# Convolution in two passes (three images, then one), and routed rows scattered from two row buffers without a copy

### What is the reference?

```python
qkv = conv1x1(ln_c(x), w_qkv)                      # 128 -> 384 channels
agg = conv1x1(conv5x5_depthwise(qkv, w_dw), w_pw, groups=48)
q, k, v = relu(...), relu(...), ...                # 32 heads of 8: 16 of qkv, 16 of agg
kv = einsum("bhnd,bhne->bhde", k, v_with_ones)
out = einsum("bhnd,bhde->bhne", q, kv)
out = out[..., :-1] / (out[..., -1:] + 1e-15)
x = x + bn(conv1x1(out, w_proj))
t = to_tokens(x)                                   # 4 x 4096 tokens of 128
probs = softmax(ln_t(t) @ gate_w + gate_b)
top_probs, top_idx = top_k(probs, 2)               # normalised to 1
t = t + sum over the 2 experts e: p_e * ((silu(h @ w1[e]) * (h @ w2[e])) @ w3[e]),  h = ln_t(t)
```

### What was edited?

The first halves of images 0, 1 and 2 run first, then a convolution pass over these three, then their second halves. After them come image 3's first half, a second convolution pass over image 3 alone, and its second half. Image 2's routing is done inside image 3's first half. The second pass loads the weights of all 48 groups again. The copy of rows is gone: an image's rows are normalised into one of two buffers, by the parity of its number, and scattered from there. VectorE writes the destination and gate of the first half into the rows; GpSimd writes those of the second half a quarter at a time, after that quarter's first scatter has landed. An image's rows now wait for the scatter of the image two before. The updated x is kept in place instead of passing through a separate buffer. Memory is laid out anew for this, and VectorE zeroes the borders of image 3's qkv. The core of the diff:

```diff
+SETS = (0, B - 1), (B - 1, B)
...
+        def all_sent(b, i):
+
+            return sm(f"scattered{b % 2}{i}"), (b // 2 + 1) * TOP * (NT // SGRP) * 16
...
+            def load_group(s, g, u):
+                first, past = SETS[s]
                 for dx in range(2):
 
                     sp.dma_start(band[:, u, dx * 8 * BW:(dx + 1) * 8 * BW], window_rows(g, dx)).then_inc(sm(f"group_in{u}"), 16)
-                sp.dma_start(patch[:, u], conv_in[bass.ds(g * DIM, DIM)].rearrange("i s n -> s i n"))\
+                sp.dma_start(patches[s][:, u], conv_in[bass.ds(g * DIM, DIM), :, first * OG:past * OG].rearrange("i s n -> s i n"))\
                     .then_inc(sm(f"group_in{u}"), 16)
-
...
+            def store_group(s, g, u):
+                first, past = SETS[s]
+                sp.wait_ge(sm("aggr_act"), s * GROUPS + g + 1 + RING)
+                sp.wait_ge(sm("aggr_dve"), s * GROUPS + g + 1 + RING)
+                dst = conv_out[bass.ds(g * DIM, DIM), :, first * AG:past * AG].rearrange("o s n -> s o n")
+                sp.dma_start(dst, sums[s][:, u]).then_inc(sm(f"aggr_stored{u}"), 16)
+
+            def convolve_sp(s):
+                first, past = SETS[s]
+                done = s * GROUPS // RING
+
+                sp.wait_ge(sm("windows_stored"), 16)
+                sp.wait_ge(sm("conv_in_stored"), 16 * 3 * (past + 1))
+
+                sp.wait_ge(sm("kv_done0"), past * batches(0))
+                sp.wait_ge(sm("qr_ready"), past * NB)
+                if s == 0:
+                    sp.wait_ge(sm("ln_turned"), B * NB)
+                    sp.wait_ge(sm("x1_filled"), B * NPOS)
+                else:
+                    sp.wait_ge(sm("qkv_done"), B * QKV)
+                    sp.wait_ge(sm("routed"), B - 1)
                 for u in range(RING):
-                    sp.wait_ge(sm("conv_done1"), it * RING + u + 1)
-                    load_group(it * RING + u + RING, u)
-                    store_group(it * RING + u, u)
...
-
+                    load_group(s, u, u)
+
+                with sp.Fori(0, GROUPS // RING - 1) as it:
+                    for u in range(RING):
+                        sp.wait_ge(sm("conv_done"), s * GROUPS + it * RING + u + 1)
+                        load_group(s, it * RING + u + RING, u)
+                        store_group(s, it * RING + u, u)
...
-            def keep(b):
-
-                pause(sp, sm("x1_added1"), b * NB + NB)
-                sp.dma_start(x1[:, bass.ds(b * TOK, TOK)], xs).then_inc(sm("x1_kept"), 16)
-
-            def send(b):
-
-                pause(sp, sm("rows_ready"), b * NB + NB)
-                pause(sp, sm("rows_free"), b + 1)
-                sp.dma_start(sendbuf[:, :, 0:C], rowbuf[:, :, 0:C]).then_inc(sm("rows_copied"), 16)
-
...
+            convolve_sp(0)
+            pause(sp, sm("num_done1"), (B - 1) * UNITS)
+            store_conv_in(B - 1)
+            convolve_sp(1)
...
-            def set_meta(b, k):
-                nc.gpsimd.tensor_copy(sendbuf[:, :, C].bitcast(I32), meta[:, k, 0].bitcast(I32)).then_inc(sm("meta_set"), 1)
-                nc.gpsimd.tensor_copy(sendbuf[:, :, C + 1], meta[:, k, 1]).then_inc(sm("meta_set"), 1)
-                pause(pool, sm("meta_set"), (b * TOP + k + 1) * 2)
-
-            def send(k, t):
-                nc.gpsimd.indirect_dma_start(rows_dram[:, :], bass.IndirectOffsetOnAxis(ap=slot[:, k, t:t + 1], axis=0),
-                                             sendbuf[:, t], None).then_inc(sm("scattered"), 16)
-
-            def sent(b, k):
-                pause(pool, sm("scattered"), (b * TOP + k + 1) * NT * 16)
-
-            with pool.Fori(0, B - 1) as b:
-                pause(pool, sm("rows_copied"), b * 16 + 16)
+            per = NT // SGRP
+
+            def set_meta(b, i):
+                tiles = slice(i * per, (i + 1) * per)
+                pause(pool, sm(f"scattered{b % 2}{i}"), (b // 2 * TOP + 1) * per * 16)
+                nc.gpsimd.tensor_copy(tokrows[:, b % 2, tiles, C].bitcast(I32), meta[:, b % 2, 1, 0, tiles].bitcast(I32))\
+                    .then_inc(sm("meta_set"), 1)
+                nc.gpsimd.tensor_copy(tokrows[:, b % 2, tiles, C + 1], meta[:, b % 2, 1, 1, tiles]).then_inc(sm("meta_set"), 1)
+                pause(pool, sm("meta_set"), (b * SGRP + i + 1) * 2)
+
+            def send(b, k, t):
+                if k and t % per == 0:
+                    set_meta(b, t // per)
+                nc.gpsimd.indirect_dma_start(rows_dram[:, :], bass.IndirectOffsetOnAxis(ap=slot[:, b % 2, k, t:t + 1], axis=0),
+                                             tokrows[:, b % 2, t], None).then_inc(sm(f"scattered{b % 2}{t // per}"), 16)
+
+            for b in range(B - 1):
                 pause(pool, sm("routed"), b + 1)
                 for k in range(TOP):
-                    set_meta(b, k)
                     for t in range(NT):
-                        send(k, t)
-                    sent(b, k)
-                pool.sem_inc(sm("rows_free"), 1)
...
+                        grid = patches[s][:, u].rearrange("p (b y x) -> p b y x", b=past - first, y=GO)
+                        for im in range(0, past - first, 2):
+                            wide = min(2, past - first - im)
+                            for t in range(4):
+                                dy, dx = t // 2, t % 2
+                                last = nc.tensor.matmul(
+                                    ps[:, 2 * u + im // 2, 0:wide * AG], band[:, u, (2 * dx + dy) * PT * BW:(2 * dx + dy + 1) * PT * BW],
+                                    grid[:, im:im + wide, dy:dy + GA, dx:dx + GA], start=(t == 0), stop=(t == 3))
...
+            convolve_pe(0)
+            for b in range(B - 1):
+                second_half_pe(b, b - 1 if b else None)
+            first_half_pe(B - 1, None, lambda: ranks(B - 2))
+            convolve_pe(1)
+            second_half_pe(B - 1, None)
...
                 def normalise(n):
                     act.wait_ge(sm("nmr_ready"), b * NB + n + 1)
                     if n == 0:
-                        after(act, "rows_copied", b * 16)
+                        act.wait_ge(sm("x1_filled"), B * NPOS)
+                        for i in range(SGRP if b >= 2 else 0):
+                            pause(act, *all_sent(b - 2, i))
...
-                    dve.wait_ge(sm("rows_free"), b + 1)
-                    nc.vector.tensor_copy(slot[:, :, :], slotf[:, :, :])
-                    nc.vector.tensor_copy(meta[:, 0, 0].bitcast(I32), dest[:])
+                    dve.wait_ge(sm("rows_ready"), b * NB + NB)
+                    for i in range(SGRP if b >= 2 else 0):
+                        dve.wait_ge(*all_sent(b - 2, i))
+                    own = meta[:, b % 2]
+                    nc.vector.tensor_copy(slot[:, b % 2], slotf[:, :, :])
+                    nc.vector.tensor_copy(tokrows[:, b % 2, :, C].bitcast(I32), dest[:])
```

More of the change, by code:

```diff
@@ L38 @@
 XRING, YRING, HRING = 8, 4, 4
+RING = 4
+SGRP = 4
 PAIRS = TILES // 2
@@ L134, in build @@
         bd = bd[:, 0]
-        oc = oc0, qr[:, 0:2]
+        meta, at = region(at, 2 * TOP, 2, NT)
+        meta = meta.rearrange("p (r k) m t -> p r k m t", r=2)
+        slot, at = region(at, 2, TOP * NT)
+        slot = slot.rearrange("p r t -> p (r t)").bitcast(I32).rearrange("p (r k t) -> p r k t", r=2, k=TOP)
+        cnt, at = region(at, 5, E)
+        cnt_i = cnt[:, 4].bitcast(I32)
+        tile_no, at = region(at, 1, TG)
+        tile_no = tile_no[:, 0]
+        oc, t0 = region(att0, 2, BT)
+        xin, t0 = region(0, TOK)
+        assert t0 <= xn0
+        qkv_flat, t0 = region(big0, 3, KB * 128)
+        assert t0 <= big0 + 3 * TOK + RING * 2 * 8 * BW
+        qkv = qkv_flat[:, :, 0:NPOS * OG].rearrange("p j (s n) -> p j s n", s=NPOS)
         wrow, t0 = region(att0, 3, 128)
@@ L175, in build @@
[L175 to L186, removed]
+        agg, t0 = region(big0, 3, NPOS, AG)
+        band, t0 = region(t0, RING, 2 * 8 * BW)
@@ new lines, in build @@
+        patches, sums = [], []
+        for s, at_s in ((0, 0), (1, xn0)):
+            n_img = SETS[s][1] - SETS[s][0]
+            patch, t0 = region(at_s, RING, n_img * OG)
+            aggr, t0 = region(t0, RING, n_img * AG)
+            patches.append(patch)
+            sums.append(aggr)
+        assert t0 <= big0
+        tnt = tok
+        tables = []
+        for at_t, past_t in ((qr_end - NB * BT, qr_end), (xn0, big0)):
+            lg, t0 = region(at_t, NT, E)
+            ha, t0 = region(t0, NT, E)
+            hb, t0 = region(t0, NT, E)
+            pick0, t0 = region(t0, NT, E)
+            pick1, t0 = region(t0, NT, E)
+            best, t0 = region(t0, 2, NT)
+            order, t0 = region(t0, 2, NT)
+            gap, t0 = region(t0, 1, NT)
+            den, t0 = region(t0, 1, NT)
+            gate, t0 = region(t0, 2, NT)
+            assert t0 <= past_t
+            tables.append((lg, ha, hb, (pick0, pick1), best, order, gap, den, gate))
@@ L412, in _ @@
-            keep(B - 1)
+            def store_group(s, g, u):
```

(127 more changed lines are left out.)

194 lines of the change are left out of this document (62 added, 132 removed).

### What does the profiler show before the change?

One profiled execution on the slowest core, in us unless ns is written; L12 is line 12 of the kernel. 1 busy time (PEld: TensorE's weight loads), 2 busy tenths in 40 slices (PEclk: granted clock), 3 DMA queues, 4 the chain that ended last, 5 costly groups with the idle time before them and its releaser, 6 DMA issues.

```text
span 1690.4 us, 29064 instructions
## 1 busy us (share of the span) xinstructions
PE 1325.3 (78%) x7417; PEld 978.8 (58%) x7418; DVE 672.2 (40%) x1892; ACT 602.0 (36%) x1295; POOL 583.3 (35%) x632
## 2 busy tenths in 40 slices
PE   2777868698999999997775784618888889999943
PEld 2373646464444444466654573407877879999922
DVE  3354554634000001015554653543333334444465
ACT  3344444542000000035352442405454545666500
POOL 3222020000000000000167565666777776666600
PEclk9998999999999999998797876858999999999955
DMA  5891515045777777774541723634332333333288
GB/s 56 139 321 50 168 50 168 0 145 138 197 200 201 201 205 199 205 248 146 156 144 49 235 92 86 205 106 114 105 88 86 88 88 89 89 84 84 66 294 302
DMA packets 217005, 240.40 MB, mean 142 GB/s; under 512 B 55545, under 2 KB 193455, under 8 KB 215038
## 3 DMA queue, kind: packets, MB, share of 16 engines
q1 hardware_dynamic: 200062, 206.00, 43.4%
q0 software_dynamic: 16896, 33.86, 6.0%
HBM read 120.70 MB, written 107.94 MB: 135 GB/s over the span
## 4 chain that ended last, share of the span: by engine, by line
PE 50%; POOL 15%; issue 11%; DMA 10%; DVE 6%; ACT 4%; SPq 3%; DVEq 0%; POOLq 0%; ACTq 0%
PE ps L809 20%; POOL rows_dram L552 12%; PE ps L900 9%; PE ps L788 4%; PE ps L910 4%; POOL expert_out L572 2%; PE ps L699 2%; PE ps L730 2%; DMA arena<-expert_out 2%; DMA expert_out<-arena 2%; DMA rows_dram<-arena 2%; DMA arena<-in_x_dram 2%; ACT arena L648 2%; PE ps L714 2%; SPq L332 1%
## 5 line engine op out<-in xcount | busy, mean ns | idle before, releaser
L809 PE MATMUL ps<-arena 128*128 128x512 f32 x768 | 330.4, 592 | 1.2 <-DVE x L1157 1.2
L572 POOL DMA_INDIRECT expert_out<-arena x272 | 268.1, 986 | 113.6 <-issue 90.8
L552 POOL DMA_INDIRECT rows_dram<-arena x256 | 252.7, 987 | 85.2 <-issue 78.5
L900 PE MATMUL ps<-arena 128*128 128x128 f32 x2176 | 269.3, 278 | 0.0
L900 PEld LDWEIGHTS ps<-arena 128*128 128x128 f32 x2176 | 255.8, 193 | 1.4 <-issue 0.5
L809 PEld LDWEIGHTS ps<-arena 128*128 128x128 f32 x768 | 145.2, 189 | 186.4 <-issue 186.4
L547 POOL COPY arena<-arena 128x32 int32<-128x32 int32 x8 | 2.2, 279 | 632.8 <-DVE arena L1342 581.0
L1098 ACT COPY arena<-arena 128x512 f32 x272 | 168.2, 618 | 82.5 <-issue 54.9
L1428 DVE TENSOR_TENSOR arena<-arena,ps 128x512 f32<-128x512 f32 x136 | 93.6, 688 | 244.5 <-ACT arena L1093 235.1
L714 PE MATMUL ps<-arena 128*128 128x144 f32 x512 | 93.2, 312 | 94.3 <-DVE arena L1148 89.7
L714 PEld LDWEIGHTS ps<-arena 128*128 128x128 f32 x512 | 79.5, 205 | 130.2 <-DVE arena L1148 100.0
(11 more groups left out here) (160 smaller groups left out, 1657.8 us busy)
## 6 DMA issues: line engine op xcount, KB each, us to landing
conv_in<-arena SPq DMA_DIRECT2D x12, 2312.0 KB, 19.3
arena<-conv_in SPq DMA_DIRECT2D x48, 578.0 KB
conv_out<-arena SPq DMA_DIRECT2D x48, 512.0 KB, 7.0
arena<-conv_out SPq DMA_DIRECT2D x12, 2048.0 KB, 11.5
arena<-rows_dram SPq DMA_DIRECT2D x272, 65.0 KB, 1.8
arena<-expert_out SPq DMA_DIRECT2D x32, 512.0 KB, 5.6
arena<-windows SPq DMA_DIRECT2D x96, 128.0 KB
arena<-in_x_dram SPq DMA_DIRECT2D x4, 2048.0 KB, 8.3
```

What stands on the lines that cost most here:

```text
L552: nc.gpsimd.indirect_dma_start(rows_dram[:, :], bass.IndirectOffsetOnAxis(ap=slot[:, k, t:t + 1], axis=0), sendbuf[:, t], None).then_inc(s ...
L572: nc.gpsimd.indirect_dma_start(expert_out[:, :], bass.IndirectOffsetOnAxis(ap=xrow[:, u, k, C:C + 1].bitcast(I32), axis=0), yr[:, u % YRIN ...
L809: last = nc.tensor.matmul(ps[:, 2 * u + im, :], band[:, u, (2 * dx + dy) * PT * BW:(2 * dx + dy + 1) * PT * BW], grid[:, 2 * im:2 * im + 2 ...
L900: last = nc.tensor.matmul(ps[:, 2 * (u % 2) + n // 2, at_col:at_col + 128], w_up[:, u % 2, k, n * 128:(n + 1) * 128], xt[:, u % 2, k], sta ...
```

### What were the times without the change?

| | |
|---|---|
| time, median of 3 runs (lowest to highest) | 1694.24 us (1694.09 to 1694.47) |
| profiled execution: its own time, span | 1692.2 us, 1690.4 us |
| granted TensorE clock, mean | 0.905 |
| TensorE matmul busy | 1325.3 us, 78% |
| VectorE, ScalarE, GpSimd busy | 40%, 36%, 35% |
| convolution pass, first to last matmul | 406.5 to 736.9 us |
| second halves, routing, wait for rows | 737.8 to 1146.7 us |
| expert stage and final sums | from 1146.7 us |

### What was expected?

The prediction took TensorE to bound the first convolution pass and SyncE's DMA issues the second. Convolution and its ends +73 us, gain -47 us: +26 us, taken a little lower, giving 1716 us, range 1680 to 1740.

### Did it help?

The kernel now needs 4.1% more time.

The changed kernel takes 1763.20 us (median; 1761.23 to 1767.03) beside 1694.36 us before: 1.0407 times as long, 95% interval 1.0388 to 1.0426. The profiled execution took 1762.38 us with a span of 1760.6 us, 70.2 us longer than the span before.

| stretch (us) | before | after | difference |
|---|---|---|---|
| first halves of images 0 to 2 | 337.8 | 339.8 | +2.0 |
| convolution, first to last matmul of each pass | 330.4 | 250.1 + 176.7 | +96.4 |
| wait behind each pass | 0.8 | 6.6 + 8.8 | +14.6 |
| image 3's first half and all second halves | 68.8 + 349.6 | 80.2 + 239.9 + 71.9 | -26.4 |
| last logits to the first transpose of the expert stage | 59.4 | 40.0 | -19.4 |

The account below looks back on a forecast made before the run.

Parts of the forecast that it names:

- The gain: Second halves and start of the expert stage: waits held by GpSimd's scatter go with two row buffers, about 47 us.
- the excess of TensorE's waits: Images 2 and 3's second halves: 13.1 + 16.7, about 30 us, goes; before the expert stage about 12 us goes.
- the part that I had left standing: Second halves: TensorE's idle time for the routing alone, 8 us per image, stays and is only moved.
- The 5 us without a row: Waits between the scatter's halves: about 5 us of gain, added without reading it from a profile row.
- The first pass: Convolution over three images: bound by TensorE, three quarters of 330.4 us, 248 us.
- The step that failed: Second convolution pass, image 3 alone: 48 groups at 3.1 to 3.3 us, bound by SyncE, about 152 us.
- The cause that I gave: Second convolution pass: SyncE's four DMA issues a group take 3.1 us, not hidden behind TensorE's 1.7 us.
- The ends of the passes: Convolution: filling and draining of another stage costs perhaps 3 us.

### Why the direction was right and the size wrong

**The main cause.** The kernel became slower because the convolution was split: with the two row buffers and a single pass over all four images it takes 1649.6 us, with the split 1763.2 us. So the split costs 114 us and the rest of the change (two row buffers without the copy, x kept in place) gains 44 us. A pass has 48 groups whatever the number of images, and each group reloads its 256 KB of weights with two DMAs and issues two more. In the first pass, over three images, TensorE still hides that (250.1 us, as full as before); in the second, over one image, it has 1.97 us of work for a group that takes 3.6 to 4.2 us to load.

**The gain was right in sum, with some luck in its terms.** I had read it from the excess of TensorE's waits, 30 us in the second halves and 12 us ahead of the expert stage, and added 5 us that no row showed: 47 us in all. The buffers without the split measured 44 us. The waits for routing came back at 8.4 to 8.7 us, the part that I had left standing, so 29.5 of the 30 us went. Ahead of the expert stage 23.45 us became 6.59 in that kernel, so 16.9 us went and not 12. The 5 us without a row made up for that; no run shows that they come from where I put them, the waits between the two halves of a scatter.

**The first pass was right.** Three quarters of 330.4 us are 248 us; it took 250.1 us.

**The step that failed is the second pass.** Of the 1716 us that I predicted I had this pass at 152 us, 48 groups at 3.1 to 3.3 us, set by SyncE's four DMA issues alone; it took 176.7 us. Two things were missing from the term for one group. The first is most of the time between the issues of one group and the next: with only the two outer dimensions of the weight loads' pattern exchanged (32 x 4 for 4 x 32, which puts the weights into the wrong partitions, so that it measures the loads but is no kernel to use) the four issues took 3.05 us, a group 3.45 us, and the pass 159.0 us, 7 us more than I had (48 such groups would be 166 us, but the first four are loaded ahead of the pass). The second is the loads, which I had put at nothing: the other 17.7 us went with that exchange. Part of this is image 2's scatter, which I had let run into this pass without a price: with the scatter alone held back the pass took 169.3 us, 7.5 us less.

**The cause that I gave was only half of it.** SyncE is busy nearly without a pause, but it is not alone in setting the pass: with the store's issue moved to ScalarE the pass took 177.0 us, and SyncE's other issues stretched, the patch's from 0.58 to about 1.47 us. The loads have a limit of their own at nearly the same height. With the dimensions exchanged and the store moved the pass took 113.9 us. Each limit hid the other: either edit alone leaves 159 us or more. With both the kernel took 1692.35 us, the time of the kernel before and 71 us less than with neither, 63 of them in the second pass. Even so it took 43 us more than the kernel with the buffers and a single pass.

What holds the weight loads is their spread over the DMA engines. With an outermost dimension of 4 at least four packets were under way for 99.6% of a stretch of the second pass, and exactly four for 41%, at a mean busy share of the engines of 0.48; with 32 exactly four for 5%, and with the store moved too for 0.6%, twelve or more for 63%. Single packets were no faster (those of 1 KB took 57 and 54 ns instead of 50). The Trainium skill, DMA: Bandwidth & Descriptors, Why a DMA increments its semaphore by 16 and not by 1, says that a DMA runs on the largest number of engines up to 16 that divides the outermost dimension on both sides; for 4 against 128 partitions that is 4 engines. By that rule, and an even spread of the 144.5 KB patch and the 128 KB store, an estimate of the mean share with those 4 engines full is 0.41; the trace has 0.48, which agrees roughly, as does the floor of four packets. The packet records do not name the engines, so which four they are is not shown.

**The ends of the passes were too small.** I gave the filling and draining of one more stage 3 us. TensorE waits 6.6 us behind the first pass and 8.8 us behind the second for the convolved keys and values, 14.6 us more than before. Issuing these loads eight groups earlier removed both waits and lengthened the passes by 10.6 us each: the kernel stayed at 1765.3 us. Beside weight loads with 4 outermost the transfer had no room: in the first pass, too, fewer than four packets were under way for only 0.2% of the time. With the exchanged pattern, and the keys and values issued where they were, the wait behind the first pass was 0.7 us, and 2.1 us with the store moved too, and that pass stayed at 250.1 us.

So the direction stood on a sum in which the loss was too small: predicted +73 us for the convolution and its ends, measured +111 us. That difference of 38 us, 25 of it in the second pass, is what put the time outside the range of 1680 to 1740 us.

### What carries over to other kernels?

A stage that is bound by TensorE hides a cost per group that does not shrink with the work. Before a pass is cut, put the fixed part of a group (bytes that are loaded again, DMA issues, the gaps between them) beside the work that is left to hide it, as a period from one group's start to the next and not as a sum of instructions.

A sequencer that is busy without pause need not be the limit: look whether the same issue takes longer than elsewhere in the trace. Where it does, it is being held up, and taking issues away brings nothing until the loads move faster; a low mean share of the DMA engines at that moment asks for a look at how many packets are under way at once, and at the outermost dimension of the pattern.

### What did the runs show of the hardware?

The time of a DMA issue on SyncE is no constant. The same 144.5 KB patch load took 0.56 to 0.59 us to issue where the loads flowed and mostly 1.3 to 2.0 us where they were held up (the second pass with the store issued by ScalarE).

The order of two outer dimensions in a load of the same 1 KB runs decided 17.7 us of a pass with four issues on SyncE and 63.1 us with three. With 4 outermost the number of packets under way rested on four for 41% of the time and hardly ever fell below; with 32 it had no such floor.

GpSimd's scatter beside the loads cost the pass 7.5 us with 4 outermost. With 32 outermost the groups came 3.45 us apart with the scatter and without it.

Moving one issue of four to another engine brought nothing with 4 outermost in the weight loads and 45 us with 32. The Trainium skill, DMA: Bandwidth & Descriptors, Issuing engines are not separate DMA queues, says that this saves only the time to initiate, which is usually small beside the DMA. That it saves nothing else agrees with the first case. In the second case the time to initiate was not small: the store's issue took 0.63 us beside 2.5 us from issue to landing, and four issues, from the first to the end of the last, took 3.05 of a group's 3.45 us.
